# Third sub-layer's attention in an eight-sub-layer kernel: f32 queries and keys in four row tiles instead of stacked bf16 parts

## The chip, the cores and the metric

The kernel runs on one core of a Trainium2 chip. The metric is the device time of one execution in microseconds (us). TensorE is called PE here, its weight loads PEld, VectorE DVE, ScalarE ACT, GpSimd POOL. ACT and DVE can read PE's accumulation memory (PSUM, eight banks of 128 partitions x 512 f32 values); POOL works on the on-chip working memory (SBUF) alone.

## What is computed

The program is a transformer of four layers, each an attention-like sub-layer and a feed-forward one, on 2048 tokens of width 128 held in SBUF as `X`. Only the attention of the second layer (the third sub-layer) is touched:

```python
def _L1_attn_ref(x, w_qkv, w_o):          # x: layer-normed, T = 2048 tokens
    D, H, G, HD = 128, 16, 4, 8           # 16 query heads, 4 key/value groups, width 8
    q, k, v = jnp.split(x @ w_qkv, [H * HD, H * HD + G * HD], axis=-1)
    q, k = _rope(_l2_qk_norm(q)), _rope(_l2_qk_norm(k))
    k, v = jnp.repeat(k, H // G, axis=2), jnp.repeat(v, H // G, axis=2)
    scores = jnp.einsum('bhqd,bhkd->bhqk', q, k) * (1 / np.sqrt(HD))
    attn = softmax(where(causal, scores, -1e30))
    return jnp.einsum('bhqk,bhkd->bhqd', attn, v).reshape(B, T, H * HD) @ w_o
```

Four query heads share one key/value group. A head is only 8 wide, so that a score matmul contracts over 8 values.

## The kernel before

`l1_attention` (L1023) has two parts after the layer norm, each a block of five engine programs with semaphores between them. The order on every engine is the order of the code.

**`l1_qkv` (L1073)** projects, normalises and rotates q and k, with tokens on partitions. The rotation ends with two DVE operations that write `qk` (L1185, L1186). From there on each f32 value is written as three bf16 parts: DVE makes part 0, a rest, part 1, a rest, part 2 (L1191 to L1199). The parts are copied side by side into `stack`, nine groups of 8 for each head, arranged so that one contraction over 72 values gives all nine products of parts; ACT copies parts 0 and 1 (L1149), DVE part 2 (L1203). PE then turns 20 heads x 16 token tiles of `stack` (L1122, bf16, eight transposes to a PSUM buffer), and DVE (L1207) and ACT (L1153) take turns in copying the turned buffers into `QS` and `KS`, with 72 values on partitions.

**`l1_core` (L1211)** does the attention. Four blocks `b` of 512 queries, four groups `g`, and for each (b, g) the key tiles t = 0 .. 4b+3 of 128 keys; one (b, g, t) is a *pair*, 160 in all, 4(b+1) to a (b, g). In the last four pairs of a (b, g), the diagonal ones, the score tile is 512, 384, 256 and 128 queries wide and its first 128 columns are masked by POOL (L1325). A pair goes through the engines like this:

- `qk(m)` (L1245) on PE: four matmuls, one for each head of the group, into two score buffers of two PSUM banks (two heads to a buffer). Buffers are numbered n = 2m, 2m+1 and there are three (n % 3). Each *half* waits for its own buffer: half n for `exp_done >= n - 2`, which is that exponential n - 3 is done.
- ACT (L1311): one exponential for each buffer, to `prob`.
- `pv(m)` (L1257) on PE, two steps later (LAG = 2): four f32 matmuls with 32 output columns each, one for each quarter of PSUM's partitions.
- At the end of a (b, g): DVE copies the sums (L1339), PE spreads the denominators (`sums`, L1280, run three steps after the last pair), DVE divides (L1343, L1345). At the end of a block b PE projects (`project`, L1288) and DVE adds to `X` (L1332).

PE's order in step s is `qk(s)`, `sums` where one is due, `pv(s-2)`, `project` where one is due.

Of the kernel before, what the change touches and what calls it, by code (L numbers as in the profile page):

```python
# [22 lines left out]
P = 128  # L23
# [999 lines left out]
def l1_attention(nc, X, K, W):  # L1023

    H, G, HD = 16, 4, 8
    with sublayer(nc) as sp:
        QS = sp.sb("q_stackT", [72, H, T], BF16)
        KS = sp.sb("k_stackT", [72, G, T], BF16)
        V = sp.sb("v_and_ones", [P, NT, G, P // G])
        with nc.Block() as block:  # L1030
            @block.gpsimd
            def _(pool):
                nc.gpsimd.memset(V[:, :, :, :], 1.0)
        l1_qkv(nc, X, K, W, QS, KS, V[:, :, :, 0:HD], H, G, HD)
        l1_core(nc, QS, KS, V, W, X, K, H, G, HD)

# [36 lines left out]
def l1_qkv(nc, sp, X, K, W, QS, KS, V, H, G, HD):  # L1073
# [12 lines left out]
    parts = sp.sb("parts", [P, 3, NT * N, HD], BF16)  # L1086
    stack = sp.sb("stack", [P, NT * N, 9, HD], BF16)

    tmp = stack[:, 0:2 * NT * N // 9 + 1, :, :].rearrange("p a i d -> p (a i d)")[:, 0:2 * NT * N * HD].bitcast(F32).rearrange(
        "p (t n d) -> p t n d", t=NT, n=N)  # L1090
    identb = sp.sb("identb", [P, P], BF16)
    psP = sp.ps("qkv", [P, 4, BANK])
    psT = sp.ps("turned", [72, 4, 2 * BANK], BF16)
    names = ("loaded qkv_ready qkv_copied sq_ready ss_ready nrm_ready eps_added rn_ready normed "
             "c_ready s_ready rotated part1 rest1 part2 rest2 part3 stacked identb_ready turned_ready dve_copied act_copied").split()
    S = {n: sp.sem(n) for n in names}
    with nc.Block() as block:
# [6 lines left out]
        def _(pe):  # L1104
# [10 lines left out]
            pe.wait_ge(S["identb_ready"], 1)  # L1115
            pe.wait_ge(S["stacked"], 3)
            st = stack[:, :, :, :].rearrange("p (t n) i d -> p t n (i d)", n=N)
# [19 lines left out]
        def _(act):
# [13 lines left out]
            for n in range(1, 2 * N, 2):  # L1151
                act.wait_ge(S["turned_ready"], n + 1)
                nc.scalar.copy(stack_out(n), psT[:, n % 4, :]).then_inc(S["act_copied"], 1)  # L1153

        @block.gpsimd
        def _(pool):
            nc.gpsimd.tensor_copy(identb[:, :], K.ident[:, :]).then_inc(S["identb_ready"], 1)

        @block.vector
        def _(dve):  # L1160
# [24 lines left out]
            nc.vector.tensor_tensor(qk[:, :, :, 0:HALF], rot[:, :, :, 0:HALF], tmp[:, :, :, 0:HALF], ALU.subtract).then_inc(S["rotated"], 1)  # L1185
            nc.vector.tensor_tensor(qk[:, :, :, HALF:HD], rot[:, :, :, HALF:HD], tmp[:, :, :, HALF:HD], ALU.add).then_inc(S["rotated"], 1)  # L1186
            dve.wait_ge(S["rotated"], 2)

            v, rest = qk[:, :, :, :].rearrange(flat), rot[:, :, :, :].rearrange(flat)
            part = [parts[:, i, :, :].rearrange("p n d -> p (n d)") for i in range(3)]  # L1190
            nc.vector.tensor_copy(part[0], v).then_inc(S["part1"], 1)  # L1191
            dve.wait_ge(S["part1"], 1)
            nc.vector.tensor_tensor(rest, v, part[0], ALU.subtract).then_inc(S["rest1"], 1)
            dve.wait_ge(S["rest1"], 1)
            nc.vector.tensor_copy(part[1], rest).then_inc(S["part2"], 1)
            dve.wait_ge(S["part2"], 1)
            nc.vector.tensor_tensor(v, rest, part[1], ALU.subtract).then_inc(S["rest2"], 1)
            dve.wait_ge(S["rest2"], 1)
            nc.vector.tensor_copy(part[2], v).then_inc(S["part3"], 1)  # L1199
            dve.wait_ge(S["part3"], 1)  # L1200
            for t in range(NT):
                for out, src in stack_views(2, t):
                    last = nc.vector.tensor_copy(out, src)  # L1203
            last.then_inc(S["stacked"], 1)
            for n in range(0, 2 * N, 2):
                dve.wait_ge(S["turned_ready"], n + 1)
                nc.vector.tensor_copy(stack_out(n), psT[:, n % 4, :]).then_inc(S["dve_copied"], 1)  # L1207
# [3 lines left out]
def l1_core(nc, sp, QS, KS, V, W, X, K, H, G, HD):  # L1211

    HPG = H // G
    Q = P // HPG
    RING = 6
    prob = sp.sb("prob", [P, RING, 2 * BANK])
    wo = sp.sb("w_o_rows", [P, G, D])
    spread = sp.sb("spread_sums", [P, HPG, Q])
# [1683 lines left out]
```

## Time and profile before

| | |
|---|---|
| median of 3 runs | 4102.65 us (4097.87 to 4115.72) |
| the profiled execution's own time | 4107.34 us |
| its span, first to last instruction | 4105.6 us |
| mean granted clock of PE over the span | 0.902 of full speed |
| PE, DVE, ACT, POOL busy | 3337.6, 2507.4, 1721.8, 1492.1 us |
| third sub-layer in the trace | from about 1669 to 2079 us |
| of it `l1_qkv` after its DMA, `l1_core` | 1686 to 1756.4, 1757.2 to 2078.8 us |

The eight sub-layers run one behind the other with a barrier between them, so that a stretch of the trace belongs to one of them alone. In the rows, `PE L1253` is line 1253 on PE. An f32 matmul shows as two records, a bf16 one and a transpose as one. A timeline row merges equal instructions: start, time from the first start to the last end, and in brackets how long the engine had been idle before and what ended that.

### The profile page before, as it was taken

The page shows a single profiled execution, that of the slowest core. Times are in us where ns is not written, and L with a number is a line of the kernel's source. Part 1 is how long each engine was busy: PE and PEld are TensorE (multiplying, and loading weights), DVE is VectorE, ACT ScalarE, POOL GpSimd, SP SyncE. Part 2 cuts the span into 40 slices and gives each one's busy share as a digit, 9 for nine tenths or more (in the row PEclk, how much of TensorE's full clock was granted, in tenths as well). Part 3 has the DMA queues.
Part 4 walks back from the last instruction along what each step waited for, and adds up shares of the span by engine and source line. Part 5 has one row for each costly group of instructions (what it writes and reads, how often), then busy time and mean ns, then how long its engine had stood idle before and what let it go on. Part 6 is the DMA issues. An engine that isn't in the chain of part 4 may idle for free. (4 is left out here: it accounts for less than half of the span.)

```text
span 4105.6 us, 52345 instructions
## 1 busy us (share of the span) xinstructions
PE 3337.6 (81%) x19328; PEld 1887.2 (46%) x19328; DVE 2507.4 (61%) x4334; ACT 1721.8 (42%) x2964; POOL 1492.1 (36%) x1144
## 2 busy tenths in 40 slices
PE   3899999999959789499969985665696686895798
PEld 2233333333323689432235543554373474354466
DVE  6676767676545889642135557997774764765211
ACT  0233333323325667488922227772462562112232
POOL 1355555655733778142100003442531530451000
PEclk9999999999979999799979997887898897966899
DMA  1000000000000000000010000000001000000100
GB/s 40 1 1 1 1 1 1 1 1 1 1 24 0 1 2 1 2 4 1 1 48 0 0 1 15 1 1 30 3 1 36 3 7 4 6 1 3 42 0 11
DMA packets 37493, 30.96 MB, mean 8 GB/s; under 512 B 15738, under 2 KB 33988, under 8 KB 36804
## 3 DMA queue, kind: packets, MB, share of 16 engines
q1 hardware_dynamic: 37252, 27.78, 2.4%
q8 instruction: 147, 2.41, 0.2%
q14 instruction: 94, 0.77, 0.1%
HBM read 26.00 MB, written 1.05 MB: 7 GB/s over the span
## 5 line engine op out<-in xcount | busy, mean ns | idle before, releaser
L478 ACT ACTIVATE prob<-ring 128x1024 f32<-128x1024 f32 (+1 forms) x320 | 286.7, 896 | 657.8 <-PE ring L384 657.8
L532 POOL TENSOR_TENSOR prob<-prob 128x1024 f32<-128x1024 f32 (+3 forms) x240 | 467.7, 1949 | 261.0 <-PE outs L400 155.8
L595 DVE TENSOR_REDUCE bank_max<-ring 128x2 f32<-128x1024 f32 (+1 forms) x320 | 337.3, 1062 | 123.5 <-PE ring L441 117.4
L381 PE MATMUL ring<-q,k 64*128 64x512 f32 (+3 forms) x1280 | 316.5, 572 | 7.8 <-DMA neg_max_rows<-neg_max_partsT 5.3
L400 PE MATMUL outs<-prob,v 128*64 128x512 f32 (+3 forms) x1280 | 305.6, 556 | 3.4 <-POOL prob L538 2.7
L1311 ACT ACTIVATE prob<-scores 128x1024 f32<-128x1024 f32 (+3 forms) x320 | 264.9, 899 | 40.6 <-PE scores L1253 37.6
L1013 PE MATMUL weights<-diag_rz,picked 128*128 128x128 f32 x2048 | 242.1, 279 | 39.4 <-ACT diag_rz L923 23.5
L1468 PE MATMUL gate<-xT,w_experts 128*128 128x512 f32 (+1 forms) x472 | 242.8, 622 | 35.3 <-POOL w_experts L1457 21.0
L895 POOL TENSOR_TENSOR all_sums<-sim_tile 128x1024 f32<-128x1024 f32 x128 | 247.9, 1967 | 60.6 <-DVE picked L979 36.0
L1670 PE MATMUL y<-wo,prod 128*128 128x128 f32 x1024 | 171.0, 345 | 111.0 <-DVE prod L1770 111.0
L1013 PEld LDWEIGHTS weights<-diag_rz,picked 128*128 128x128 f32 x2048 | 236.2, 195 | 44.2 <-ACT diag_rz L923 23.9
L1478 PEld LDWEIGHTS y<-w_all,hidden 128*128 128x128 f32 x1888 | 222.7, 193 | 42.3 <-issue 30.1
L1478 PE MATMUL y<-w_all,hidden 128*128 x1888 | 223.9, 276 | 7.9 <-DVE hidden L1521 6.4
L1670 PEld LDWEIGHTS y<-wo,prod 128*128 128x128 f32 x1024 | 164.9, 257 | 135.7 <-DVE prod L1770 135.7
L1511 DVE SCALAR_TENSOR_TENSOR X<-y,expert_weights,X 128x128 f32<-128x128 f32 x272 | 76.2, 341 | 214.7 <-PE y L1478 214.7
L1457 POOL COPY w_experts<-w_all 128x704 f32 (+1 forms) x17 | 11.1, 696 | 494.4 <-SPq L1453 494.4
L381 PEld LDWEIGHTS ring<-q,k 64*128 64x128 f32 x1280 | 101.4, 186 | 181.3 <-issue 114.7
L917 ACT ACTIVATE all_exps<-all_sums,neg_best 128x512 f32<-128x512 f32 x256 | 170.6, 681 | 28.3 <-DVE picked L979 22.8
L979 DVE SCALAR_TENSOR_TENSOR picked<-all_sums,best,all_exps 128x512 f32<-128x512 f32 x256 | 176.3, 734 | 2.4 <-PE weights L1013 1.7
L1325 POOL TENSOR_TENSOR prob<-prob,causal_k 128x256 f32<-128x256 f32 x128 | 90.9, 729 | 216.5 <-ACT prob L1311 216.5
L1497 ACT ACTIVATE sigmoid<-gate 128x512 f32<-128x512 f32 (+1 forms) x108 | 64.3, 596 | 240.5 <-PE up L1468 240.5
L1517 DVE TENSOR_TENSOR silu<-sigmoid,gate 128x512 f32<-128x512 f32 (+1 forms) x108 | 73.7, 683 | 136.1 <-ACT sigmoid L1497 136.1
(440 smaller groups left out, 7118.6 us busy)
## 6 DMA issues: line engine op xcount, KB each, us to landing
rope_tables<-const_xpos SPq DMA_DIRECT2D x2, 2048.0 KB
w_all<-in_L_ffn_W SPq DMA_DIRECT2D x1, 2048.0 KB, 8.3
w_all<-in_L_ffn_W SPq DMA_DIRECT2D x4, 512.0 KB, 9.3
w_all<-in_L_ffn_Wg SPq DMA_DIRECT2D x1, 1584.0 KB, 7.1
w_all<-in_L_ffn_Wu SPq DMA_DIRECT2D x1, 1584.0 KB, 11.1
wqkv<-in_L_ffn_wqkv SPq DMA_DIRECT2D x2, 768.0 KB
w_all<-in_L_ffn_Wd SPq DMA_DIRECT2D x2, 576.0 KB, 12.1
wq<-in_L_ffn_w_q SPq DMA_DIRECT2D x1, 1024.0 KB, 7.9
```

The lines of the kernel that those rows point to most:

```text
L381: nc.tensor.matmul(ps[:, h * BANK:h * BANK + w], k32[r, p % 2, k * P:(k + 1) * P], q32[r, p % 2, cols], start=True, stop=False)
L400: last = nc.tensor.matmul(psZ[r, BANK - w:BANK], V[:, p % 2, k, r], prob[:, n % PROBS, h * BANK:h * BANK + w], start=(k == 0), stop=(k == ...
L478: nc.scalar.activation(prob[:, n % PROBS, :].rearrange(two, h=2)[:, :, 0:w], ring(("qk", n)).rearrange(two, h=2)[:, :, 0:w], ACT.Exp).then ...
L532: nc.gpsimd.tensor_tensor(to, to, prob[:, n % PROBS, :].rearrange(two, h=2)[:, :, 0:w], ALU.add).then_inc(S["summed"], 1)
L595: nc.vector.tensor_reduce(bmax[:, :, t, j], both[:, :, 0:w], axis=AX_X, op=ALU.max).then_inc(S["dve_used"], 1)
L895: nc.gpsimd.tensor_tensor(sums[:, n % RING, :].rearrange("p (i j) -> p i j", j=NK), bcast(simt[:, u % 2, h, :].unsqueeze(2), [P, NK, NK]), ...
L979: nc.vector.scalar_tensor_tensor(out=picked[:, n % RING, half], in0=sums[:, n % RING, half], scalar=best[:, u % 2, h, TOP - 1:TOP], in1=ps ...
L1013: last = nc.tensor.matmul(psW[:, u % 2, e // TPB, (e % TPB) * P:(e % TPB + 1) * P], picked[:, n % RING, e * P:(e + 1) * P], diag[:, n % RI ...
L1311: nc.scalar.activation(prob[:, n % RING, :].rearrange(two, j=2)[:, :, 0:w], psS[:, n % 3, :].rearrange(two, j=2)[:, :, 0:w], ACT.Exp, scal ...
L1468: last = nc.tensor.matmul((psG, psU)[i][0:rows[c], n % 2, :], w1[:, u, i, c * P:c * P + rows[c]], xT[:, b * BANK:(b + 1) * BANK], start=Tr ...
L1478: last = nc.tensor.matmul(psY[:, g % 2, j * D:(j + 1) * D], hid[0:rows[c], g % 2, c, j * P:(j + 1) * P], w2_all[0:rows[c], c, bass.ds(eu * ...
L1670: last = nc.tensor.matmul(psY[:, b, j * D:(j + 1) * D], prod[i][:, t * P:(t + 1) * P], wo[:, bass.ds(cu * U + u, 1), :].rearrange("p a n - ...
```

## The change

Queries and keys stay f32. The bf16 parts, `stack` and their copies are gone. Instead POOL fills two tiles `spreadK` (128 x 2048) and `spreadQ` (128 x 8192) with zeros at the start of the block, and the last two rotation operations become ten, each a fifth as large, that write the eight values of a head to the start of a 32-wide slot: one `spreadQ` tile holds head c of each of the four key groups. PE turns 80 such f32 tiles of 128 x 128 instead of 320 bf16 ones of 128 x 72; DVE and ACT share 20 copies of 128 x 512 f32 instead of 40 of 72 x 1024 bf16. Afterwards key group g lies on partitions 32g .. 32g+31 of `KS`, and of `QS`.

In `l1_core` a pair is (b, h, t): head h of each group. Its four score matmuls are f32, and each reads 32 partitions of its own, so that they fall into four row tiles of PE. `qk(m)` has one wait ahead of all four: `exp_done >= 2m - 1`, which is that exponential 2m - 2 is done. The semaphore for ACT still rises behind the second and the fourth matmul. `pv`, the exponentials, the masks, `sums` and `project` keep their shapes and counts; the output weights are reordered on the host.

```diff
-        QS = sp.sb("q_stackT", [72, H, T], BF16)
-        KS = sp.sb("k_stackT", [72, G, T], BF16)
+        QS = sp.sb("q_headsT", [P, H // G, T])
+        KS = sp.sb("k_headsT", [P, T])
...
-            pe.wait_ge(S["stacked"], 3)
-            for n in range(2 * N):
+            pe.wait_ge(S["rotated"], 2 * KINDS)
+            for n in range(KINDS * NB):
                 if n >= 4:
                     pe.wait_ge(S["dve_copied" if n % 2 == 0 else "act_copied"], (n - 4) // 2 + 1)
-                for j in range(8):
-                    last = nc.tensor.transpose(psT[:, n % 4, j * P:(j + 1) * P], st[:, (n % 2) * 8 + j, n // 2, :], identb[:, :])
+                for j in range(TPB):
+                    t = part * TPB + j
+                    src = spreadQ[:, t, kind, :, :] if kind < HPG else spreadK[:, t, :, :]
+                    last = nc.tensor.transpose(psT[:, n % 4, j * P:(j + 1) * P], src.rearrange("p g r -> p (g r)"), K.ident[:, :])
...
-            for i, done in ((0, "part1"), (1, "part2")):
-                act.wait_ge(S[done], 1)
-                for t in range(NT):
-                    for out, src in stack_views(i, t):
-                        last = nc.scalar.copy(out, src)
-                last.then_inc(S["stacked"], 1)
...
+            nc.gpsimd.memset(spreadK[:, :, :, :], 0.0).then_inc(S["zeroed"], 1)
+            nc.gpsimd.memset(spreadQ[:, :, :, :, :], 0.0).then_inc(S["zeroed"], 1)
...
+            dve.wait_ge(S["zeroed"], 2)
+            for c in range(KINDS):
+                lo, hi = slice(0, HALF), slice(HALF, HD)
+                nc.vector.tensor_tensor(slot(c)[:, :, :, lo], of(rot, c)[:, :, :, lo], of(tmp, c)[:, :, :, lo], ALU.subtract).then_inc(S["rotated"], 1)
+                nc.vector.tensor_tensor(slot(c)[:, :, :, hi], of(rot, c)[:, :, :, hi], of(tmp, c)[:, :, :, hi], ALU.add).then_inc(S["rotated"], 1)
...
-                for i in range(2):
-                    n = 2 * m + i
-                    if n >= 3:
-                        pe.wait_ge(S["exp_done"], n - 2)
-                    for j in range(2):
-                        last = nc.tensor.matmul(psS[:, n % 3, j * BANK:j * BANK + w], KS[:, g, t * P:(t + 1) * P],
-                                                QS[:, g * HPG + 2 * i + j, (b + 1) * BANK - w:(b + 1) * BANK], start=True, stop=True)
-                    last.then_inc(S["qk_done"], 1)
+                if m >= 1:
+                    pe.wait_ge(S["exp_done"], 2 * m - 1)
+                for g in range(G):
+                    rows = slice(g * Q, (g + 1) * Q)
+                    last = nc.tensor.matmul(psS[:, (2 * m + g // 2) % 3, g % 2 * BANK:g % 2 * BANK + w], KS[rows, t * P:(t + 1) * P],
+                                            QS[rows, h, (b + 1) * BANK - w:(b + 1) * BANK], start=True, stop=True)
+                    if g % 2 == 1:
+                        last.then_inc(S["qk_done"], 1)
```

On PE, at the end of `l1_qkv`, the order of the program changes like this (`turned` is the PSUM buffer of the transposes):

```order
 L1112 MATMUL qkv<-w_qkv,xT 128x192 x16
-L1122 MATMUL turned<-identb,stack 72x128 x320
+L1123 MATMUL turned<-ident,q_spread 128x128 x64
+L1123 MATMUL turned<-ident,k_spread 128x128 x16
 L1097 UNCONDITIONAL_BRANCH
```

A quarter of the transposes is left, each with 128 columns of weights in f32 in place of 72 in bf16.

On PE in `l1_core`, two pairs of block b = 1 before the change, a full one and a narrower one. The name in brackets is that of the first user of the semaphore; number 20 is `exp_done` in this block:

```order
L1253 MATMUL scores<-q_stackT,k_stackT 128x512 [waits ln_std_ready_20]
L1253 MATMUL scores<-q_stackT,k_stackT 128x512
L1253 MATMUL scores<-q_stackT,k_stackT 128x512 [waits ln_std_ready_20]
L1253 MATMUL scores<-q_stackT,k_stackT 128x512
L1268 MATMUL outs<-prob,v_and_ones 32x512 [waits ln_std_ready_20]
L1268 MATMUL outs<-prob,v_and_ones 32x512 x3
L1253 MATMUL scores<-q_stackT,k_stackT 128x384 [waits ln_std_ready_20]
L1253 MATMUL scores<-q_stackT,k_stackT 128x384
L1253 MATMUL scores<-q_stackT,k_stackT 128x384 [waits ln_std_ready_20]
L1253 MATMUL scores<-q_stackT,k_stackT 128x384
```

The same place after the change:

```order
L1234 MATMUL scores<-q_headsT,k_headsT 128x512 [waits ln_std_ready_20]
L1234 MATMUL scores<-q_headsT,k_headsT 128x512 x3
L1250 MATMUL outs<-prob,v_and_ones 32x512 [waits ln_std_ready_20]
L1250 MATMUL outs<-prob,v_and_ones 32x512 x3
L1234 MATMUL scores<-q_headsT,k_headsT 128x384 [waits ln_std_ready_20]
L1234 MATMUL scores<-q_headsT,k_headsT 128x384 x3
```

The number and order of matmuls is the same; the second wait of a pair has moved ahead of its first matmul.

## Rows read from the trace of the kernel before

**Rows 1.** Timeline (start us, us, engine line op out<-in xcount [idle before]), end of `l1_qkv`.
```profile
1712.08 1.49 DVE L1185 TENSOR_TENSOR qk<-rotated,stack 128x1280 f32<-128x1280 f32 x1
1716.54 18.80 ACT L1149 COPY stack<-parts 128x384 bf16<-128x384 bf16 x64 [15.70 <-DVE parts L1191]
1735.48 19.81 PE L1122 MATMUL turned<-identb,stack 128*72 128x128 bf16 x320 [41.43 <-ACT stack L1149]
1752.60 3.82 ACT L1153 COPY k_stackT<-turned 72x1024 bf16<-72x1024 bf16 x4
1757.25 0.99 PEld L1253 LDWEIGHTS scores<-q_stackT,k_stackT 72*128 72x128 bf16 x6 [2.12 <-issue]
```

**Rows 2.** Timeline of PE in `l1_core`, nine starts of `qk` or `pv` in block b = 1.
```profile
1826.70 1.04 PE L1253 MATMUL scores<-q_stackT,k_stackT 72*128 72x512 bf16 x4
1827.67 1.06 PE L1268 MATMUL outs<-prob,v_and_ones 128*32 128x512 f32 x8
1828.67 0.82 PE L1253 MATMUL scores<-q_stackT,k_stackT 72*128 72x384 bf16 x4
...
1830.42 0.61 PE L1253 MATMUL scores<-q_stackT,k_stackT 72*128 72x256 bf16 x4
...
1831.96 0.40 PE L1253 MATMUL scores<-q_stackT,k_stackT 72*128 72x128 bf16 x4
...
1833.07 1.04 PE L1253 MATMUL scores<-q_stackT,k_stackT 72*128 72x512 bf16 x4
...
1834.61 1.04 PE L1253 MATMUL scores<-q_stackT,k_stackT 72*128 72x512 bf16 x4
...
1835.93 1.30 PE L1253 MATMUL scores<-q_stackT,k_stackT 72*128 72x512 bf16 x4
...
1839.02 1.04 PE L1253 MATMUL scores<-q_stackT,k_stackT 72*128 72x512 bf16 x4
```

**Rows 3.** Groups of `l1_core` (xcount | busy us, mean ns of one | idle before): exponentials.
```profile
L1311 ACT ACTIVATE prob<-scores 128x1024 f32<-128x1024 f32 x224 | 214.6, 1027 | 27.0 <-PE scores L1253 25.4
```

**Rows 4.** Timeline: ACT's run of exponentials, PE's wait for one, DVE behind an f32 matmul.
```profile
1782.95 0.30 PEld L1280 LDWEIGHTS sums_and_y<-z_sums,spread_sums 128*128 128x128 f32 x2
...
1784.11 3.36 DVE L1343 RECIPROCAL rden<-sums_and_y 128x512 f32<-128x512 f32 x1 [1.28 <-PE sums_and_y L1280]
...
1786.76 5.61 ACT L1311 ACTIVATE prob<-scores 128x1024 f32<-128x1024 f32 x6 [0.77 <-PE scores L1253]
...
1789.67 0.11 PEld L1253 LDWEIGHTS scores<-q_stackT,k_stackT 72*128 72x128 bf16 x2 [0.57 <-ACT prob L1311]
```

**Rows 5.** Timeline of DVE: copies of the sums in block b = 0, one for each (b, g).
```profile
1775.38 0.69 DVE L1339 COPY z_sums<-outs 128x512 f32<-128x512 f32 x1 [0.71 <-PE outs L1268]
...
1782.14 0.69 DVE L1339 COPY z_sums<-outs 128x512 f32<-128x512 f32 x1 [0.71 <-PE outs L1268]
```

**Rows 6.** Groups: f32 transposes, a DVE operation on 256 elements, a fill on POOL.
```profile
L2070 PE MATMUL turned<-ident,prob 128*128 128x128 f32 x512 | 72.6, 287 | 29.7 <-POOL prob L2048 16.7 <-DVE probT L2152 13.0
...
L2680 DVE TENSOR_TENSOR mixed<-mixed,from_state 128x256 f32<-128x256 f32 x16 | 6.8, 425 | 0.6
...
L1033 POOL MEMSET v_and_ones<- 128x2048 f32 x1 | 1.8, 1809 | 12.0 <-POOLq L57 12.0
```

**Rows 7.** Timeline: f32 transposes behind a pause of PE, in the sixth sub-layer.
```profile
2849.41 3.65 PE L1833 MATMUL turned<-ident,y 128*128 128x128 f32 x16 [23.45 <-PEq L1901]
```

**Rows 8.** Stretches (window: us, busy us (x) of PE, PEld, DVE, ACT, POOL, granted clock, DMA, GB/s).
```profile
1735.40:1737.00 1.60, 1.52 (x15) 1.55 (x16) 0.44 (x1) 0.00 (x0) 0.00 (x0) 0.50 0.05 10
...
1739.00:1741.00 2.00, 2.00 (x39) 2.00 (x38) 1.31 (x2) 1.96 (x3) 0.00 (x0) 1.00 0.00 0
...
1757.20:1766.00 8.80, 7.54 (x33) 1.79 (x34) 0.00 (x0) 6.27 (x9) 6.15 (x10) 0.62 0.12 30
```

**Rows 9.** Timeline of PE in the first sub-layer: f32 scores in two row tiles.
```profile
280.57 1.13 PE L381 MATMUL ring<-q,k 64*128 64x512 f32 x4
281.54 0.38 PE L384 MATMUL ring<-neg_max_rows,ones_of_three 64*128 64x512 bf16 x2
```

More of the change, by code:

```diff
@@ L1184, in _ @@
             dve.wait_ge(S["s_ready"], 2)
[L1185 to L1205, printed above, removed]
+            dve.wait_ge(S["zeroed"], 2)
[3 more added lines that the diff above has]
+                nc.vector.tensor_tensor(slot(c)[:, :, :, hi], of(rot, c)[:, :, :, hi], of(tmp, c)[:, :, :, hi], ALU.add).then_inc(S["rotated"], 1)
+            for n in range(0, KINDS * NB, 2):
                 dve.wait_ge(S["turned_ready"], n + 1)
-                nc.vector.tensor_copy(stack_out(n), psT[:, n % 4, :]).then_inc(S["dve_copied"], 1)
+                nc.vector.tensor_copy(spread_out(n), psT[:, n % 4, :]).then_inc(S["dve_copied"], 1)
 @scoped
@@ L1213, in l1_core @@
     HPG = H // G
-    Q = P // HPG
+    Q = P // G
     RING = 6
     prob = sp.sb("prob", [P, RING, 2 * BANK])
-    wo = sp.sb("w_o_rows", [P, G, D])
-    spread = sp.sb("spread_sums", [P, HPG, Q])
+    wo = sp.sb("w_o_rows", [P, HPG, D])
+    spread = sp.sb("spread_sums", [P, G, Q])
     zs = sp.sb("z_sums", [P, BANK])
     rden = sp.sb("rden", [P, BANK])
-    ZT = sp.sb("zT", [P, 2, G, BANK])
+    ZT = sp.sb("zT", [P, 2, HPG, BANK])
     psS = sp.ps("scores", [P, 3, 2 * BANK])
@@ L1224, in l1_core @@
     psD = sp.ps("sums_and_y", [P, BANK])
-    groups = [(b, g) for b in range(NB) for g in range(G)]
-    pairs = [(b, g, t) for b, g in groups for t in range(TPB * (b + 1))]
-    last_of = {(b, g): m for m, (b, g, t) in enumerate(pairs)}
-    diagonal = [t >= TPB * b for b, g, t in pairs]
+    groups = [(b, h) for b in range(NB) for h in range(HPG)]
+    pairs = [(b, h, t) for b, h in groups for t in range(TPB * (b + 1))]
+    last_of = {(b, h): m for m, (b, h, t) in enumerate(pairs)}
+    diagonal = [t >= TPB * b for b, h, t in pairs]
     masks_to = [2 * sum(diagonal[:m + 1]) for m in range(len(pairs))]
@@ L1265, in pv @@
                     pe.wait_ge(S["exp_done"], 2 * m + 2)
-                for h in range(HPG):
-                    n = 2 * m + h // 2
-                    last = nc.tensor.matmul(psO[h * Q:(h + 1) * Q, BANK - w:BANK], V[:, t, g, :], prob[:, n % RING, h % 2 * BANK:h % 2 * BANK + w],
+                for g in range(G):
+                    n = 2 * m + g // 2
+                    last = nc.tensor.matmul(psO[g * Q:(g + 1) * Q, BANK - w:BANK], V[:, t, g, :], prob[:, n % RING, g % 2 * BANK:g % 2 * BANK + w],
                                             start=(t == 0), stop=(t == TPB * b + TPB - 1), skip_group_check=True)
@@ L1274, in sums @@
                     pe.wait_ge(S["spread_set"], 2)
-                elif k % G == 0:
-                    pe.wait_ge(S["y_added"], k // G)
+                elif k % HPG == 0:
+                    pe.wait_ge(S["y_added"], k // HPG)
                 else:
@@ L1284, in project @@
                     pe.wait_ge(S["wo_loaded"], 16)
-                pe.wait_ge(S["z_done"], G * (b + 1))
+                pe.wait_ge(S["z_done"], HPG * (b + 1))
                 for j in range(TPB):
-                    for g in range(G):
-                        last = nc.tensor.matmul(psD[:, j * D:(j + 1) * D], ZT[:, b % 2, g, j * P:(j + 1) * P], wo[:, g, :], start=(g == 0), stop=(g == G - 1))
+                    for h in range(HPG):
+                        last = nc.tensor.matmul(psD[:, j * D:(j + 1) * D], ZT[:, b % 2, h, j * P:(j + 1) * P], wo[:, h, :], start=(h == 0), stop=(h == HPG - 1))
                 last.then_inc(S["y_ready"], 1)
@@ L1298, in _ @@
                     pv(s - LAG)
-                if s - 3 in after and after[s - 3] % G == G - 1:
-                    project(after[s - 3] // G)
+                if s - 3 in after and after[s - 3] % HPG == HPG - 1:
+                    project(after[s - 3] // HPG)
         @block.scalar
@@ L1304, in _ @@
             for n in range(2 * len(pairs)):
-                b, g, t = pairs[n // 2]
+                b, h, t = pairs[n // 2]
                 w = width(b, t)
@@ L1332, in add @@
                 nc.vector.tensor_tensor(xb, xb, psD[:, :], ALU.add).then_inc(S["y_added"], 1)
-            for k, (b, g) in enumerate(groups):
-                dve.wait_ge(S["pv_done"], last_of[b, g] + 1)
+            for k, (b, h) in enumerate(groups):
+                dve.wait_ge(S["pv_done"], last_of[b, h] + 1)
                 if k >= 1:
@@ L1339, in _ @@
                 nc.vector.tensor_copy(zs[:, :], psO[:, :]).then_inc(S["z_copied"], 1)
-                if g == 0 and b >= 1:
+                if h == 0 and b >= 1:
                     add(b - 1)
@@ L2891 @@
     w_o = np.zeros((P, 4, D), np.float32)
[L2892 removed]
+    w_o.reshape(4, 32, 4, D)[:, 0:8] = np.asarray(inputs["L1_attn_w_o"]).reshape(4, 4, 8, D).transpose(0, 2, 1, 3)
     arrays["in_l1_w_o"] = w_o
```

50 lines of the change are left out of this document (24 added, 26 removed).

## The prediction

> **What bounds the kernel now.** I read the timeline of the third sub-layer from its start, then single starts on PE, then the rate of ACT by itself. Two stretches matter, and they have different limits.
>
> The end of `l1_qkv` is a chain with little overlap [rows 1]. The last rotation starts on DVE at 1712.08 us. ACT's 64 copies into `stack` begin behind the first bf16 part at 1716.54 and take 18.80 us; PE had been idle for 41 us when its 320 transposes start at 1735.48, and they take 19.81 us, with the copies out of PSUM beside them. ACT's last copy ends at 1752.60 + 3.82 = 1756.42, and `l1_core` starts 0.8 us later.
>
> In `l1_core` the reader is to look at the distance between starts on PE [rows 2]. A full pair goes from 1826.70 (`qk`) to 1827.67 (`pv`) to 1828.67 (next `qk`): 0.97 + 1.00 = 1.97 us, with no gap. The steps that follow last 1.75, 1.53, 1.12 us (the diagonal ones), then 1.54 and 1.32 for the first two of the next (b, g), 3.09 for the third, in which `sums` stands, then 1.97 again. ACT is not far behind: one exponential over 1024 columns takes 1.03 us [rows 3], but six in a row take 5.61, so that they follow each other by (5.61 - 1.03) / 5 = 0.92 us [rows 4]; two need 1.84 of the 1.97. So PE sets the pace, and ACT has 0.13 us to spare in a full pair. In block b = 0, where all pairs are diagonal, a (b, g) takes 1782.14 - 1775.38 = 6.76 us [rows 5].
>
> **The change at the end of `l1_qkv`.** Until 1712.08 nothing moves. POOL's two fills are 5 times the 1.81 us fill [rows 6], 9.1 us from the start of the block; they end some 20 us ahead of the rotation, with POOL idle otherwise. If that cover were gone they would cost their end's distance to 1712. The ten rotation operations have 256 elements each. Such an operation takes 0.425 us alone [rows 6]; I take 0.35 in a row (operations overlap in part) and keep 0.425 as the other end. 3.5 us, to 1715.6. Then 80 f32 transposes. At full clock one takes 72.6 / 512 = 0.142 us [rows 6], behind a pause 3.65 / 16 = 0.228 [rows 7]. Before, PE's clock stood at 0.50 when the transposes began and at 1.00 from 1739, some 3.5 us on [rows 8]. So 16 slow ones, 3.6 us, and 64 fast, 9.1 us: to 1728.4. The copies take turns on two engines, one each for 1.13 us of transposes, and hide. With a last copy of 0.8 us the part ends at 1729.2 in place of 1756.4: **27.2 us won**. Slow operations take 0.75 of it; transposes at half clock throughout cost 80 x 0.228 = 18.2 instead of 12.7, and leave 21.7.
>
> The trace has the granted clock at 1.00 in 1739 to 1741, while PE did transposes alone, as it had since 1735.48 [rows 1, 8]. The Trainium skill (TensorE: Matmul & The Clock Gate, Part 4) says that transposes do not raise the clock, since they do not count as busy. By it the gain would be 21.7, not 27.2; the row speaks against it and I go by the row.
>
> **The change in `l1_core`: PE's own work.** Two row tiles of f32 at 512 columns take 1.13 us from weight load to end, and the next matmul starts 0.97 after the first [rows 9]. A lone f32 matmul in all rows (`sums`) takes from 1782.95 to 1784.08, also 1.13, and DVE starts 0.03 later [rows 4]. So the second tile came free. I take four tiles to start the next instruction after 1.02, with 0.05 for the added weight loads, against 0.97 for four bf16 matmuls in turn: PE alone would need 2.02 in a full pair, 0.05 more. The bounds: nothing more (0.97), and two tiles at a time (2.0).
>
> **The change in `l1_core`: the moved wait.** This is the large term. Three score buffers serve two halves. Before, the first half of `qk(m)` went ahead while exponential 2m - 2 ran, since it waits for 2m - 3. Now all four matmuls stand behind exponential 2m - 2, the first one of the pair before; `pv(m-2)` is queued behind them. Exponential 2m in turn needs `qk(m)`. That closes a loop: exponential 2m-2, `qk(m)`, exponential 2m. Its length: from the start of an exponential to the weight load that waits for it, 1.07 us (the third of the run starts at 1786.76 + 2 x 0.92 = 1788.60, PE's load at 1789.67 [rows 4]); then 1.13 + 0.03 for an f32 `qk` until ACT starts, and 0.04 for four tiles instead of two: 1.20. Together **2.27 us**, against 1.97. The exponential between, 2m - 1, needs only 0.92 and is hidden; so are masks and `pv`, which get more time than before. Without the allowance the loop is 2.23.
>
> Now step by step for one (b, g), each the longer of the loop and PE's work. First step: 1.54 becomes 2.27, +0.73. Second: 1.32 becomes 2.27, +0.95. Third: 1.02 + 1.02 + 1.00 with `sums` is 3.04 against 3.09, -0.05. Every further full one: +0.30; there are 2, 6 and 10 of them for b = 1, 2, 3 (4b + 1 full pairs less those three). Diagonal ones: at 384 columns the loop shortens by 0.21 on PE and as much on ACT, to 1.86, +0.11; the last two are PE's, +0.07 and +0.06. Sums: +2.47, +3.67, +4.87. For b = 0 the four steps are 2.27, 1.86, 2.61 (0.60 + 1.02 + 1.00, the one with `sums`) and 1.18: 7.92 against 6.76, +1.16. Four (b, h) each: 4 x (1.16 + 2.47 + 3.67 + 4.87) = **48.7 us lost**. Two small terms: `project` makes three steps longer than the loop, where 0.05 counts, not 0.30: -0.75. And the block's first 9 us run at a clock of 0.62 [rows 8], where an f32 pack streams twice as long in the loop: between 0 and 3, I take +1.5.
>
> **The sum.** -27.2 + 48.7 - 0.75 + 1.5 = +22.2. The profiled execution took 4107.34 and would take 4129.6; it stands 0.1% above the median of the runs, so the median goes from 4102.65 to about 4125, +0.54%. Of the 160 steps the loop sets 116 (100 at full width, 16 at 384 columns) and PE 44; 0.01 us in the loop is worth 1.2 us.
>
> About 0.5%, 20.5 us, is what a measurement of this kernel can tell from no change, and the forecast lies right at it.
>
> **The rivals.**
> - *The same mechanism, a little smaller* (no measurable change). Loop 2.23 and no extra weight loads: 116 x 0.04 = 4.6 us less from the loop, 44 x 0.05 = 2.2 less from the steps that PE sets, hence +15, 4118. For it: the second row tile came free [rows 9]. Against: four tiles have eight loads, two have four. The forecast's own spread, 4112 to 4135, holds both signs: 0.42 slower, 0.30 no change.
> - *The pack is not whole.* If four tiles end 0.25 us later than two, both kinds of steps grow by 0.2 more: 160 x 0.2 = +32, 4157. If only two run at a time, the first half is ready as before but PE needs 2.0 + 1.00 in a full pair: +0.73 over the forecast in 100 steps, and with the narrow steps about +115 in all, 4240. No row has four row tiles; the four column tiles of `pv`, 1.06 for eight passes [rows 2], speak for a whole pack. Chances 0.12 and 0.04.
> - *Faster: the loop does not bind.* If the first two tiles end well ahead of the others, as the first two bf16 matmuls do today, ACT starts early. The loop decides only above 2.02, which is the first half ready within 0.95 us of its load. Then only PE's 0 to 0.05 a step is lost, 0 to 8 us over 160 steps; with -27.2 that is -27 to -19, 4080. Against it: two tiles [rows 9] start together and end together, the second pass of both last. 0.06.
> - *The gain at the end of `l1_qkv` is smaller*, 21.7 by half clock: 4130, within the spread above. Another 0.04 slower for a DMA, fill or barrier that appears there; 0.02 for no change with a smaller loss and a smaller gain.
>
> On the pack, the Trainium skill (TensorE: Matmul & The Clock Gate, Part 3) gives a measured factor of 3.07 for four row tiles of 32 at 512 columns. By that page, as an estimate, four f32 matmuls at this trace's 1.06 each would take 4 x 1.06 / 3.07 = 1.38; it is the case of a pack that is not whole. No row here has such a pack.
>
> **How the numbers follow.** The time is that of the likeliest case, 4125. Low end 4106, where loop and loads have their lower bounds and the first block no penalty; high end 4150, in the incomplete pack. Left out are the case of two at a time, the faster one and the outer tails, about 0.2. Slower 0.42 + 0.12 + 0.04 + 0.04 = 0.62; no change 0.32; faster 0.06.
>
> **What would show it.** In the profile after: the last copy of `l1_qkv` some 27 us earlier; full pairs in `l1_core` 2.27 us apart on PE; every weight load of the scores released by ACT with PE idle for some 0.2 us before it; ACT, gapless before, waiting some 0.4 us for PE once a pair; one (b, h) of b = 3 longer by 4.9 us. A pair distance at 2.0 would refute the loop, one at 3.0 the pack, and first and last start of the eight passes tell how they run. The prediction is wrong if the first half is released much before the second, or if the ten small operations on DVE or the transposes take several us more.

## The result and the profile after

The changed kernel takes 4129.6 us (median of 13 runs, 4120.8 to 4145.3) against 4102.65 for the kernel before (13 runs, 4095.2 to 4115.7): ratio 1.0061, 95% interval 1.0048 to 1.0075, or +20 to +31 us. The same kernel measured a second time gives 1.0051 (1.0035 to 1.0068). It is slower, by about 0.6%, as forecast; the profiled execution took 4132.0 us.

The timeline of the end of `l1_qkv` after the change, which answers to [rows 1]:

```profile
1712.94 0.43 DVE L1185 TENSOR_TENSOR q_spread<-rotated,rotated_by_sin 128x256 f32<-128x256 f32 x1
1713.28 0.42 DVE L1186 TENSOR_TENSOR q_spread<-rotated,rotated_by_sin 128x256 f32<-128x256 f32 x1
...
1715.96 0.42 DVE L1186 TENSOR_TENSOR k_spread<-rotated,rotated_by_sin 128x256 f32<-128x256 f32 x1
...
1716.44 8.59 PE L1123 MATMUL turned<-ident,q_spread 128*128 128x128 f32 x64 [21.52 <-DVE k_spread L1186]
...
1724.86 1.91 PE L1123 MATMUL turned<-ident,k_spread 128*128 128x128 f32 x16
...
1726.81 0.59 ACT L1149 COPY k_headsT<-turned 128x512 f32<-128x512 f32 x1 [0.29 <-PE turned L1123]
```

From the first rotation operation to the end of the last copy it is 1727.40 - 1712.94 = 14.5 us, against 1756.42 - 1712.08 = 44.3 in [rows 1]: 29.9 us won. The PE transposes 1716.44 to 1726.77 are 80 in 10.3 us. The ten DVE operations start 0.34 us apart.

PE in `l1_core`, b = 1, to be laid beside [rows 2]:

```profile
1817.23 1.14 PE L1234 MATMUL scores<-q_headsT,k_headsT 32*128 32x512 f32 x8 [0.54 <-ACT prob L1293]
1818.30 0.42 PE L1250 MATMUL outs<-prob,v_and_ones 128*32 128x128 f32 x8
1819.48 1.14 PE L1234 MATMUL scores<-q_headsT,k_headsT 32*128 32x512 f32 x8 [0.76 <-ACT prob L1293]
1820.55 1.12 PE L1262 MATMUL sums_and_y<-z_sums,spread_sums 128*128 128x512 f32 x2
1821.61 1.07 PE L1250 MATMUL outs<-prob,v_and_ones 128*32 128x512 f32 x8
1822.60 1.14 PE L1234 MATMUL scores<-q_headsT,k_headsT 32*128 32x512 f32 x8
1823.67 1.06 PE L1250 MATMUL outs<-prob,v_and_ones 128*32 128x512 f32 x8
1824.86 1.14 PE L1234 MATMUL scores<-q_headsT,k_headsT 32*128 32x512 f32 x8
```

Full pairs are 1819.48 - 1817.23 = 2.25 and 1824.86 - 1822.60 = 2.26 us apart, in place of 1.97. The eight records of a pack, two for each f32 matmul, take 1.14 us and the next matmul starts 1.07 after the first. ACT and the weight loads in the same place (start, us, instruction, what ended the idle time):

```profile
1818.40 1.94 ACT L1293 ACTIVATE prob<-scores 128x1024 f32<-128x1024 f32 x2 [0.31 <-PE scores L1234]
1819.48 0.31 PEld L1234 LDWEIGHTS scores<-q_headsT,k_headsT 32*128 32x128 f32 x8 [1.02 <-ACT prob L1293]
...
1820.66 1.94 ACT L1293 ACTIVATE prob<-scores 128x1024 f32<-128x1024 f32 x2 [0.31 <-PE scores L1234]
```

Here the loop can be read off: exponential starts 1818.40, the load it releases 1819.48 (1.08 later), the next pair's first exponential 1820.66 (1.18 later). The exponentials now come in twos with 0.31 us of waiting between, where they were gapless [rows 4]. In the view of waits for 1731 to 2100 us (us in total, times, longest):

```profile
PEld scores L1234 <- ACT prob L1293: 146.4, 155, 1.7
ACT prob L1293 <- PE scores L1234: 79.7, 128, 3.9
```

In the same view of the kernel before, for 1757 to 2080 us, ACT waits 37.6 us for PE in 46 waits. DVE's copies of the sums, for three heads of b = 3 after the change, and the last sum into `X`:

```profile
1981.00 0.69 DVE L1321 COPY z_sums<-outs 128x512 f32<-128x512 f32 x1 [31.42 <-PE outs L1250]
...
2015.85 0.69 DVE L1321 COPY z_sums<-outs 128x512 f32<-128x512 f32 x1 [27.84 <-PE outs L1250]
...
2050.69 0.69 DVE L1321 COPY z_sums<-outs 128x512 f32<-128x512 f32 x1 [27.84 <-PE outs L1250]
...
2096.45 0.69 DVE L1314 TENSOR_TENSOR X<-X,sums_and_y 128x512 f32<-128x512 f32 x1 [5.91 <-PE sums_and_y L1270]
```

One (b, h), which takes the place of a (b, g), is the distance between two of these copies: 34.84 us for b = 3, against 30.0 before. The same distances for b = 0, 1, 2 are 7.99, 16.84 and 25.84 us, against 6.76, 14.28 and 22.14. In all `l1_core` takes 369.0 us (1728.17 to 2097.14) against 321.6: 47.4 lost. With the 29.9 won, the sub-layer is 17.5 us longer. Below, "the sub-layer" of a run is the time from the end of PE's projection (`qkv`) to the start of the last sum into `X`: 384.1 us before, 401.5 after.

Some of the rest shows in the sixth sub-layer, where the code of [rows 7] runs a second time (PE there, after the change; PEq is PE's instruction sequencer):

```profile
3156.89 2.94 PE L2208 MATMUL y<-w,hidden 128*128 128x128 f32 x24 [1.56 <-DVE hidden L2247]
3171.67 3.65 PE L1815 MATMUL turned<-ident,y 128*128 128x128 f32 x16 [11.83 <-PEq L1883]
3177.22 6.02 PE L1909 MATMUL qkv<-wqkv,hT 128*128 128x512 f32 x10 [1.90 <-PEq L57]
```

In the kernel before, the same transposes follow a wait of 7.27 us, and from the end of `y` to `qkv` it is 14.2 us in place of 3177.22 - 3159.83 = 17.4: 3.2 us more, in code that the diff does not touch.

### The profile page after: what moved, and what is told of

Its sections match the earlier page's. It is cut to its first block and busy times, and to the rows that moved or that the text cites. A ratio compares the mean times of both kernels' runs of the same rounds, so it can differ in the third digit from the quotient of the medians.

```text
span 4130.3 us, 53032 instructions
## 1 busy us (share of the span) xinstructions
PE 3359.2 (81%) x19728; PEld 1887.2 (46%) x19728; DVE 2486.5 (60%) x4295; ACT 1694.6 (41%) x2890; POOL 1500.3 (36%) x1145
## 5 line engine op out<-in xcount | busy, mean ns | idle before, releaser
L1234 PE MATMUL scores<-q_headsT,k_headsT 32*128 32x512 f32 (+3 forms) x1280 | 162.4, 577 | 30.4 <-ACT prob L1293 20.9
L917 ACT ACTIVATE all_exps<-all_sums,neg_best 128x512 f32<-128x512 f32 x256 | 170.5, 681 | 28.3 <-DVE picked L979 22.9
L1321 DVE COPY z_sums<-outs 128x512 f32<-128x512 f32 x16 | 11.1, 692 | 253.4 <-PE outs L1250 253.4
```

## The experiments

Three questions: is the loop what sets the 2.25 us (each expectation gives it as theory A); what is a pack of row tiles worth; where does the change in the sixth sub-layer come from.

**Two waits in place of one.** The changed kernel with each half behind its own buffer again:

```diff
-                if m >= 1:
-                    pe.wait_ge(S["exp_done"], 2 * m - 1)
                 for g in range(G):
+                    if g % 2 == 0 and 2 * m + g // 2 >= 3:
+                        pe.wait_ge(S["exp_done"], 2 * m + g // 2 - 2)
```

> The changed kernel with the wait of qk(m) split again as before: the first two row tiles wait for exponential 2m-3, the last two for 2m-2. Theory A (the loop of exponential 2m-2, qk(m), exponential 2m holds because a pack of four writes two thirds of the score buffers, wherever the wait stands): the second half starts some 0.1 us behind the first, PE grows by that, and a full pair settles near 2.13 us against 2.25; total about 12 us below the changed kernel, still 5 to 15 above the kernel before. Theory B (the moved wait alone makes the loop): pair at PE's own 2.02 to 2.06, total 20 to 25 us below the changed kernel, about equal to before. Theory C (halves that start apart do not share the array): pair at 2.9, total over 70 us above the changed kernel.

Measured: 4116.9 us (12 runs), 1.0027 (1.0012 to 1.0042); the sub-layer 387.8, 3.7 over the kernel before. That is a net figure: `l1_core` takes 353.7 us, 32.1 more than before, and the end of `l1_qkv` 16.0, 28.3 less. PE in b = 3:

```profile
2014.67 1.14 PE L1234 MATMUL scores<-q_headsT,k_headsT 32*128 32x512 f32 x8
2015.74 1.06 PE L1250 MATMUL outs<-prob,v_and_ones 128*32 128x512 f32 x8
2016.73 1.31 PE L1234 MATMUL scores<-q_headsT,k_headsT 32*128 32x512 f32 x8
2017.97 1.06 PE L1250 MATMUL outs<-prob,v_and_ones 128*32 128x512 f32 x8
2018.97 1.14 PE L1234 MATMUL scores<-q_headsT,k_headsT 32*128 32x512 f32 x8
```

The pairs are 2.06 and 2.24 apart in turn, 2.15 on average. In every second one the two halves of the pack start apart and it takes 1.31. So the loop holds, near the 2.13 of theory A, wherever the wait stands. Moving the wait makes the sub-layer 13.7 us longer (13.2 by the second trace of the changed kernel, further down).

**The joint wait alone, in the kernel before.** One wait, for the later exponential, ahead of the four bf16 matmuls:

```diff
+                if m >= 1:
+                    pe.wait_ge(S["exp_done"], 2 * m - 1)
                 for i in range(2):
                     n = 2 * m + i
-                    if n >= 3:
-                        pe.wait_ge(S["exp_done"], n - 2)
```

> The kernel before with one wait ahead of all four bf16 matmuls, as in the change, and nothing else of it. Theory A (the loop needs both the one wait and a pack that ends together): the first half is ready 0.65 us after its load, the loop is 1.07 + 0.65 = 1.72, PE's 1.97 hides it in full pairs; only the first two steps of a (b, g) grow, from 1.54 and 1.32 to 1.72: 5 to 9 us above before (0.1 to 0.2%). Theory B (one wait costs what the change lost): full pairs at 2.25, 30 us or more above before.

Measured: 4112.1 us (12 runs), 1.0005 (0.9989 to 1.002): not to be told from the kernel before. The sub-layer is 6.1 us longer.

```profile
1994.24 1.04 PE L1253 MATMUL scores<-q_stackT,k_stackT 72*128 72x512 bf16 x4
1995.21 1.07 PE L1268 MATMUL outs<-prob,v_and_ones 128*32 128x512 f32 x8
1996.21 1.04 PE L1253 MATMUL scores<-q_stackT,k_stackT 72*128 72x512 bf16 x4
```

Full pairs keep their 1.97 us. So the wait alone costs little, as theory A said: with four matmuls in turn the first half is ready in about half the time, and the loop stays under PE's own work. The pack is not cheap without the moved wait, though. In `l1_core` the pack with a wait for each half costs 32.1 us, the joint wait without the pack 6.0, and the two at once 47.4 (45.3 in the second trace), so that 7 to 9 us need both.

**The exponentials cut short.** In the changed kernel, each exponential covers half of its columns from the 13th pair on and leaves out the rest; PE's work is the same.

```diff
+                e = w if n < 4 * RING else w // 2
-                nc.scalar.activation(prob[...][:, :, 0:w], psS[...][:, :, 0:w], ACT.Exp,
+                nc.scalar.activation(prob[...][:, :, 0:e], psS[...][:, :, 0:e], ACT.Exp,
```

> The changed kernel with exponentials over half the columns from the thirteenth pair on (the other half of the columns is left out, so the work of ACT is cut and nothing else). Theory A (the loop sets the pace): an exponential of 512 instead of 1024 columns takes 0.61 instead of 1.03, the loop is 1.83, below PE's own work, and a full pair falls to PE's 2.06 (1.07 for the f32 pack, 0.99 for pv), total 20 to 25 us below the changed kernel. Theory D (PE's own work sets 2.25 and ACT's wait is a consequence): the pair stays at 2.25.

Measured: 4105.7 us (one run); the sub-layer 377.0.

```profile
2001.74 1.14 PE L1234 MATMUL scores<-q_headsT,k_headsT 32*128 32x512 f32 x8
2002.81 1.07 PE L1250 MATMUL outs<-prob,v_and_ones 128*32 128x512 f32 x8
2003.81 1.14 PE L1234 MATMUL scores<-q_headsT,k_headsT 32*128 32x512 f32 x8
```

Pairs fall to 2.07 us, with no gap on PE. An exponential is on the path that sets the pace after the change, and PE's own work in a full pair is 1.07 + 1.00 = 2.07 us. That is the third part of the cost: even with the loop out of the way `l1_core` takes 342.9 us, 21.3 more than before. A full pair and the whole of `l1_core`, side by side:

| kernel | full pair, us | `l1_core`, us |
|---|---|---|
| before | 1.97 | 321.6 |
| before, joint wait | 1.97 | 327.6 |
| changed, short exponentials | 2.07 | 342.9 |
| changed, a wait for each half | 2.15 | 353.7 |
| changed, first and second trace | 2.25 | 369.0, 366.9 |

Of the 0.28 us that a full pair grows, 0.10 are PE's own work on f32, 0.08 the loop that the pack closes, and 0.10 the moved wait.

**Fewer row tiles.** All four score matmuls in the same 32 rows, or in two tiles (they then read the queries and keys of one group or of two, so that the scores of the others are not computed). Each run has one of the two new lines:

```diff
-                    rows = slice(g * Q, (g + 1) * Q)
+                    rows = slice(0, Q)                        # one row tile
+                    rows = slice(g % 2 * Q, (g % 2 + 1) * Q)  # two row tiles
```

> The changed kernel with all four f32 score matmuls reading partitions 0 to 31, one row tile in place of four (so every head gets the scores of key group 0: a part of the computation is changed). If row tiles are what makes four f32 matmuls take 1.14 us together, they now run in turn at about 1.0 each and a full pair takes 4.9 to 5.1 us, total 300 to 360 us above the changed kernel. If four f32 matmuls with 32 rows would overlap anyway, the pair stays near 2.25.

> The changed kernel with the score matmuls of key groups 2 and 3 reading partitions 0 to 63, where groups 0 and 1 lie: two row tiles in place of four (a part of the computation is changed: groups 2 and 3 get the scores of 0 and 1). If two f32 packs of two run in turn, the pack takes 2.0 to 2.1 us and a full pair 3.0 at full clock, total 105 to 125 us above the changed kernel. If fewer row tiles also lower the granted clock, as one row tile did (0.50), the pair is near 6 us and the total 450 us or more above.

Measured with two tiles: 4217.2 us (one run); the sub-layer 489.4, or 87.9 over that of the changed kernel.

```profile
2001.47 1.99 PE L1234 MATMUL scores<-q_headsT,k_headsT 32*128 32x512 f32 x8
2003.39 1.06 PE L1250 MATMUL outs<-prob,v_and_ones 128*32 128x512 f32 x8
2004.38 1.99 PE L1234 MATMUL scores<-q_headsT,k_headsT 32*128 32x512 f32 x8
```

The pack takes 1.99 us, the pair 2.91; PE has no gap. The loss is below the 105 to 125 us that was expected. Measured with one tile: 4990.1 us (one run), 860 over the changed kernel in place of 300 to 360.

```profile
2200.26 7.19 PE L1234 MATMUL scores<-q_headsT,k_headsT 32*128 32x512 f32 x8
2207.38 1.94 PE L1250 MATMUL outs<-prob,v_and_ones 128*32 128x512 f32 x8
2209.24 6.34 PE L1234 MATMUL scores<-q_headsT,k_headsT 32*128 32x512 f32 x7
```

A pair takes 9.0 us where about 5 was expected. `pv`, which was not changed, takes 1.94 in place of 1.06, so the clock has halved. The view of stretches says it outright (us, busy us (x) of PE, PEld, DVE, ACT, POOL, granted clock, DMA, GB/s):

```profile
1736.00:1745.00 9.00, 9.00 (x24) 4.58 (x24) 0.00 (x0) 2.81 (x4) 2.89 (x4) 0.50 0.00 0
...
2200.20:2209.20 9.00, 9.00 (x20) 2.69 (x16) 0.00 (x0) 2.05 (x2) 0.00 (x0) 0.50 0.00 0
```

PE is busy throughout and its granted clock is 0.50, which is 1.2 GHz; with two or four row tiles it is 1.00 (2.4 GHz) in full pairs. Over the whole of `l1_core` the mean is 0.53. In a few short stretches it is 1.00, as over 1790.7 to 1797.5 us, and there one pack runs from end to end:

```profile
1793.00 3.69 PE L1234 MATMUL scores<-q_headsT,k_headsT 32*128 32x512 f32 x8
1796.63 0.64 PE L1250 MATMUL outs<-prob,v_and_ones 128*32 128x256 f32 x8
```

The next matmul starts 3.63 us after the first, so that a full pair at the high clock would be about 3.63 + 1.00 = 4.6, below the 4.9 to 5.1 expected; the rest of the 9.0 is the clock. One row tile needs 3.63 us for what two do in 1.92 and four in 1.07.

**Row tiles with bf16 parts.** If the f32 pack's length is what closes the loop, bf16 in the same four row tiles should open it. Each value is written as two bf16 parts, and the four products of parts fill a 32-row slot (4 x 8): one record for each head in place of two. The scores are less exact than in f32, and than with the three parts of the kernel before. Each half has its own wait, and the layout of the changed kernel stays, with the parts made by DVE and spread by DVE and ACT.

```diff
-    spreadQ = sp.sb("q_spread", [P, NT, HPG, G, ROWS])
-    spreadK = sp.sb("k_spread", [P, NT, G, ROWS])
+    spreadQ = sp.sb("q_spread", [P, NT, HPG, G, ROWS], BF16)
+    spreadK = sp.sb("k_spread", [P, NT, G, ROWS], BF16)
+    parts = sp.sb("parts", [P, 2, NT, N, HD], BF16)
...
+            # products 0..3 of a slot are q_i k_j: q has parts 0, 0, 1, 1 and k has 0, 1, 0, 1
+            at = (2 * i + twice if c < HPG else 2 * twice + i) * HD
...
-                if m >= 1:
-                    pe.wait_ge(S["exp_done"], 2 * m - 1)
                 for g in range(G):
+                    if g % 2 == 0 and 2 * m + g // 2 >= 3:
+                        pe.wait_ge(S["exp_done"], 2 * m + g // 2 - 2)
```

> The four row tiles of the change with bf16 in them: every f32 value is split into two bf16 parts (not three), and the 32 rows of a slot hold all four products of parts, so that the scores are less exact than f32 ones. The waits are split as in the kernel before. If the loop and PE's own work are what the change lost, a pack of four bf16 matmuls takes about 0.45 us, the loop is 1.07 + 0.48 = 1.55 and PE needs 1.5: ACT's 1.84 sets a full pair, and l1_core takes 20 to 30 us less than before. The end of l1_qkv from the last rotation to the last copy takes 18 to 22 us against 44 before and 14.5 after. Total 4050 to 4065, 1.0 to 1.3% below before. If the pack of bf16 row tiles is slower than streaming (four tiles write PSUM at twice the rate of the f32 pack), PE needs 2.0 and the total is 4075 to 4090.

Measured: 4063.8 us (6 runs), 0.9896 (0.9868 to 0.9923); the sub-layer 333.2, which is 50.9 less than before: 22.5 less in `l1_core` and 28.3 less at the end of `l1_qkv`. It beats both kernels.

```profile
1978.61 0.91 PE L1250 MATMUL scores<-q_headsT,k_headsT 32*128 32x512 bf16 x4
...
1980.44 0.91 PE L1250 MATMUL scores<-q_headsT,k_headsT 32*128 32x512 bf16 x4
```

The same stretch on ACT:

```profile
1969.75 12.99 ACT L1309 ACTIVATE prob<-scores 128x1024 f32<-128x1024 f32 x14
```

Pairs are 1.83 us apart and ACT has no gap: its 14 exponentials follow each other by (12.99 - 1.02) / 13 = 0.92 us, two to a pair. ACT has become the bound. The end of `l1_qkv` takes 16.0 us, as in the second trace of the f32 kernel, against 18 to 22 expected. Against the changed kernel three things differ at once, the type, one record in place of two, and the wait for each half; what each is worth is not shown, nor what the kernel before would take with two parts in place of three.

**The changed kernel once more**, to have its spread beside these runs.

> The changed kernel once more, beside the kernel before on the same chip. In its first trace the third sub-layer is 17.5 us longer than before, while the times differ by 25. If the sub-layer is all of it, the ratio is now 1.0035 to 1.005 and the sub-layer is again 17 to 18 us longer; if something outside the sub-layer is slower with the changed kernel, the ratio is again 1.006 and the rest of the span is 5 us or more longer than in the runs of the kernel before and of the variants.

Measured: 4124.7 us (10 runs), 1.0051 (1.0035 to 1.0068); the sub-layer 401.0, 16.9 more than before. The two parts differ from the first trace. The end of `l1_qkv` takes 16.0 us in place of 14.5, since the transposes began at 1717.28 and the granted clock was still 0.50 in 1721 to 1723 us; and `l1_core` takes 366.9 in place of 369.0, with the clock at 1.00 from its start:

```profile
1721.00:1723.00 2.00, 2.00 (x11) 2.00 (x10) 0.69 (x1) 0.88 (x2) 0.00 (x0) 0.50 0.00 0
...
1730.60:1739.40 8.80, 6.62 (x64) 2.02 (x64) 0.00 (x0) 7.05 (x10) 6.08 (x10) 1.00 0.09 32
```

The rest of the span, without the sub-layer, is 3716.4 us here, 3728.8 in the first trace and 3721.5 before. It varies by 12 us between two executions of the same kernel, so that neither side of the expectation is decided.

**More instructions for PE.** PE's wait for its own instructions in the sixth sub-layer is 7.3 us in the kernel before, also with the joint wait, 7.2 in the bf16 one, and 11.6 to 11.8 in all with f32 scores. The f32 scores add 400 records to PE's program (19328 against 19728 in the page). Here the kernel before gets 400 tiny ones where PE idles:

```diff
+            pe.wait_ge(S["qkv_copied"], NT)
+            for _ in range(400):
+                nc.tensor.matmul(psP[0:8, 0, 0:8], identb[:, 0:8], identb[:, 0:8], start=True, stop=True)
             pe.wait_ge(S["stacked"], 3)
```

> The kernel before, with 400 matmuls of 8 columns added to PE's program at the end of the third sub-layer's projections, in the 41 us in which PE waits for nothing but its turn; their results are not used. The change adds 400 records to PE's program as well, elsewhere. If PE's later start at the sixth sub-layer's second layer comes from the length of PE's program, its wait for its own instructions there goes from 7.3 us to about 11.7, and the whole takes 3 to 5 us more than before (or 2 less than that, if the transposes behind the added matmuls start warm). If that wait has another cause, it stays at 7.3 us, and the time is that of before or some 2 us under it.

Measured: 4107.9 us (10 runs), 1.0006 (0.9991 to 1.0021); sub-layer 384.1, as before. The wait (us in total, times, longest):

```profile
PE turned L1836 <- PEq L1904: 7.0, 1, 7.0
```

The number of instructions alone is not the cause. What is left is where that code falls in PE's program, or something that belongs to f32 scores. The same lines in the changed kernel, with `K.ident` in f32 for `identb`, 400 and 100 times, move all that follows:

> The changed kernel, with 400 f32 matmuls of 8 columns added to PE's program at the end of the third sub-layer's projections, where PE waits for the rotation; their results are not used. The kernel before with 400 such matmuls in bf16 kept PE's wait for its own instructions at the sixth sub-layer's second layer at 7.0 us, so that the number of instructions alone is ruled out. If it depends on where that code falls in PE's program, moving all later code by 400 matmuls changes the wait from 11.7 us to another value in at least one of this run and its partner with 100. If it belongs to what the kernels with f32 scores share, it stays between 11.6 and 11.9 us in both. Beside that, the 64 fast transposes start warm: the last copy of the projections ends up to 2 us earlier behind the rotation's end (12.5 in place of 14.5 us after its first operation). In all 0 to 2 us less than the changed kernel, or some 4 more off if the wait falls.

> The same with 100 f32 matmuls of 8 columns. If PE's wait for its instructions depends on where the code falls, this run or its partner with 400 shows another value than 11.7 us; if it belongs to the f32 scores, both show 11.6 to 11.9. The matmuls are over some 10 us before the transposes, which then begin at half clock as in the changed kernel.

The wait with 400, and with 100:

```profile
PE turned L1818 <- PEq L1886: 7.1, 1, 7.1
```

```profile
PE turned L1818 <- PEq L1886: 6.9, 1, 6.9
```

Both fall by over 4 us, and from the end of `y` to `qkv` it is 14.1 and 14.2 us again. The f32 scores are still there, so they alone are not the cause; nor is the number of instructions. What fits all the runs is the place of the code in PE's program, which these matmuls move. What it meets at the one place and not at the others is open. The totals cannot show 3 us: 4133.2 (9 runs), 1.005 (1.0034 to 1.0066), and 4118.7 (one run). With 400, a part of the expectation missed: the added matmuls ran to 1716.0 us, past the rotation's end, so the transposes began 1.3 us late, and they began at half clock (0.50 until 1720); the sub-layer is 403.8, 2.3 more. With 100 it is 401.6.

## Why the prediction was right

**The sign, the size and the loop hold; the share given to the moved wait does not.** Forecast 4125 (4106 to 4150), slower; measured 4129.6. The terms, by the first trace:

| term | forecast us | measured us |
|---|---|---|
| end of `l1_qkv` | -27.2 | -29.9 |
| full pair, loop | 2.27 | 2.25 |
| PE's own work in a full pair | 2.02 | 2.07 (short exponentials) |
| (b, h) of b = 0, 1, 2, 3 longer by | 1.16, 2.47, 3.67, 4.87 | 1.23, 2.56, 3.70, 4.84 |
| `l1_core` | +49.45 | +47.4 |
| the sub-layer | +22.2 | +17.5 (second trace +16.9) |
| elsewhere | 0 | +3.2 shown |

- *The end of `l1_qkv`.* The ten DVE operations were right (3.4 us). The f32 transposes were mis-sized: 0.142 us at full clock, from the group in [rows 6], against 0.11 here: 64 in 8.59 us and the last 16 in 1.91, with some 12 at half clock at the start. 64 x 0.03 is 2 of the 2.7 us. In the second trace the gain is 28.3, with more transposes at half clock.
- *Clock during transposes.* It went from 0.50 to 1.00 while PE did only transposes, as in [rows 8]: 1.00 in 1720 to 1724 us. That is again against what the Trainium skill says (TensorE: Matmul & The Clock Gate, Part 4); by its rule the gain would have been 21.7 us and it was 29.9.
- *The loop.* Its two legs were 1.07 and 1.20, measured 1.08 and 1.18. That it goes through the exponential is shown by the short exponentials (2.25 to 2.07). The prediction puts it down to the moved wait and calls that the large term; with a wait for each half the pair is still 2.15 and `l1_core` 32.1 us longer than before. The moved wait is 13 to 15 of the 45 to 47 us.
- *PE's own work.* Mis-sized: 0.10 us a full pair, not 0.05. So the rival in which the loop does not bind would have cost more than its 0 to 8 us: with short exponentials the blocks b = 1 to 3, from the last copy of the sums of b = 0 to the end of `l1_core`, take 309.2 us, 19.5 more than before. The sum comes out all the same, because in 116 of the 160 steps the loop is longer and covers this.
- *`l1_core`.* 2 us below the sum, of which the cold start is 1.7: block b = 0, from the start of the core to its last copy of the sums, grew by 4.5 us, against 4 x 1.16 + 1.5 in the sum. The clock was higher there than before: 0.81 over the first 8.8 us, against 0.62 in [rows 8], and 1.00 in the second trace, where the block grew by 2.9 us. So the +1.5 had the wrong sign, or was nothing. Why the clock was higher is not shown. The stretch in the first trace (columns as above):

```profile
1728.20:1737.00 8.80, 6.71 (x52) 2.12 (x56) 0.00 (x0) 6.44 (x9) 5.56 (x10) 0.81 0.08 30
```

- *What the sum lacked.* PE's later instructions in the sixth sub-layer, 3.2 us. Sub-layer and this give 20.7, inside the interval of 20 to 31 for the first set and of 14 to 28 for the second. That the total was met to within 5 us is in part luck: these 3.2 us, which the prediction did not have, made up for the larger gain in `l1_qkv` and the smaller loss in `l1_core`. What remains, some 4 us and up to 10 by the interval, is within the spread of runs: the time behind the last sum into `X` varies from 4117.4 - 2096.7 = 2020.7 to 4130.3 - 2096.5 = 2033.8 us in two executions of the same kernel.
- *The rivals.* "The pack is not whole" falls: 1.14 us against 1.13 for a pair of tiles, though the next matmul starts 1.07 after the first and not 0.97, which is twice the allowance of 0.05. Two at a time, which it bounded by 2.0 for the pack, measures 1.99 when made so. "The loop does not bind" falls: ACT waits 0.31 us per pair. The estimate of 1.38 us that was worked out by the Trainium skill (TensorE: Matmul & The Clock Gate, Part 3) is not borne out either, but the page's factor of 3.07 is not at fault. The 1.06 us for one f32 matmul was: four in one row tile take 3.63 us in turn at a granted clock of 1.00, or 0.91 each, and 3.63 / 1.07 is a factor of 3.4, near the page's.

## What to carry to other kernels

Before making several matmuls one pack, follow each result to its consumer: a pack finishes its members together, and with fewer buffers than two full sets the wait of its last member closes a loop over the consumer and the pack's full length. Compare the loop with both engines' own work, and price the parts one by one: in `l1_core` the pack with a wait for each half cost 32.1 us, the joint wait alone 6.0, both at once 45 to 47. A net figure hides this: the sub-layer with the pack and split waits was only 3.7 us longer, because 28.3 were won ahead of `l1_core`. When the consumer is nearly as busy as PE, a pack pays only if it shortens PE's work below the consumer's, as it did in the run with one bf16 record for each head (1.83 us, ACT's pace, against 2.07), and the two of f32 did not.

## What the runs showed of the hardware

- Four f32 matmuls of 512 columns in four row tiles of 32 rows take 1.14 us, and the next matmul starts 1.07 after the first. Two of them in two tiles of 64 rows: 1.13 and 0.97. Four in two tiles of 32 rows: 1.99 and 1.92. In one tile: 3.69 and 3.63 at a granted clock of 1.00, 7.19 and 7.12 at 0.50.
- With one tile of 32 rows used, PE was busy for 1223 of 1228 us and the granted clock was 0.53 on average. It was 1.00 when these matmuls began, at 1729.7 us, and was 0.50 over 1733 to 1736, though PE had no gap. With two tiles of 32 rows it was 0.99 over 1800 to 2180 us. While 400 f32 matmuls of 8 columns ran, for 22 us, it was 0.50 over 1697 to 1716.
- PE waited for its own instructions ahead of the same transposes for 11.6 to 11.8 us or for about 7, without any change near them, and 100 or 400 matmuls put in far ahead of them moved it from the one to the other. A diff that adds or removes PE instructions can move the time of sub-layers far behind it by some 3 us.
